# Remainders of four product pairs per chunk formed by an accumulating DMA in a three-layer feature-crossing kernel

**Profiler page.** One profiled execution on the slowest core, in us unless ns is written; L12 is line 12 of the kernel. 1 busy time (PEld: TensorE's weight loads), 2 busy tenths in 40 slices (PEclk: granted clock), 3 DMA queues, 4 the chain that ended last, 5 costly groups with the idle time before them and its releaser, 6 DMA issues.

```text
span 2479.4 us, 32883 instructions
## 1 busy us (share of the span) xinstructions
PE 2387.7 (96%) x8972; PEld 1624.7 (66%) x8972; DVE 2267.2 (91%) x2004; ACT 1459.4 (59%) x1738; POOL 2137.3 (86%) x1379
## 2 busy tenths in 40 slices
PE   0889999999999999999999999999999999999999
PEld 0556666666666666666666766666666666666666
DVE  1789999999999989999998999999999999999997
ACT  1456665665656656665655656656565665656654
POOL 6599999889988888998888988898898889988864
PEclk9999999999999999999999999999999999999999
DMA  2847666666756757666666756757666666756751
GB/s 91 287 156 232 224 201 200 205 214 204 252 181 203 240 166 230 217 201 205 205 218 200 229 190 191 243 189 231 215 200 208 205 215 204 252 173 198 243 176 49
DMA packets 277471, 504.67 MB, mean 204 GB/s; under 512 B 24737, under 2 KB 35505, under 8 KB 277185
## 3 DMA queue, kind: packets, MB, share of 16 engines
q1 hardware_dynamic: 256960, 499.02, 60.9%
q0 software_dynamic: 20480, 5.28, 1.6%
HBM read 478.66 MB, written 25.57 MB: 203 GB/s over the span
## 4 chain that ended last, share of the span: by engine, by line
PE 88%; POOL 7%; issue 3%; DMA 1%; DVE 1%; ACT 0%; POOLq 0%; SPq 0%; ACTq 0%
PE acc L827 84%; POOL loP L475 3%; POOL emb L465 3%; PE misc L867 1%; PE misc L875 1%; PE misc L868 1%; PE misc L836 1%; PE misc L882 0%; DMA rot<-x_scratch 0%; DVE zP L742 0%; DMA x_scratch<-x0T 0%; ACT hiD L588 0%; DVE zD L746 0%; DVE loD L754 0%; DMA emb<-in_tbl,ids_sb 0%
## 5 line engine op out<-in xcount | busy, mean ns | idle before, releaser
L475 POOL TENSOR_TENSOR loP<-zP,hiP 128x1024 fp32r<-128x1024 f32 (+1 forms) x576 | 1375.0, 2398 | 149.5 <-PE acc L827 94.2
L827 PE MATMUL acc<-zF,wF 128*128 128x512 f32 (+2 forms) x1920 | 902.1, 595 | 0.0
L583 ACT ACTIVATE hiP<-zP 128x1024 fp32r<-128x1024 f32 (+1 forms) x576 | 609.5, 1058 | 349.0 <-DVE zP L742 233.7
L588 ACT ACTIVATE hiD<-zD 128x1024 fp32r<-128x1024 f32 x448 | 459.6, 1026 | 540.2 <-DVE zD L746 317.4
L465 POOL DMA_INDIRECT emb<-in_tbl,ids_sb x640 | 608.5, 951 | 168.9 <-issue 150.0
L754 DVE TENSOR_TENSOR loD<-zD,hiD 128x1024 fp32r<-128x1024 f32 x448 | 548.0, 1223 | 76.1 <-ACT hiD L588 70.3
L827 PEld LDWEIGHTS acc<-zF,wF 128*128 128x128 f32 (+2 forms) x1920 | 361.3, 189 | 285.1 <-issue 247.4
L827 PE MATMUL acc<-hiP,wL 128*128 128x512 f32 (+1 forms) x1152 | 530.6, 461 | 3.4 <-ACT hiP L583 3.4
L827 PE MATMUL acc<-hiP,wH 128*128 128x512 f32 (+1 forms) x1152 | 454.2, 394 | 0.0
L827 PE MATMUL acc<-loP,wH 128*128 128x512 f32 (+1 forms) x1152 | 408.2, 436 | 19.7 <-POOL loP L475 19.6
L827 PE MATMUL acc<-hiD,wL 128*128 128x512 f32 x896 | 403.1, 450 | 4.4 <-ACT hiD L588 4.3
(11 more groups left out here) (73 smaller groups left out, 2142.7 us busy)
## 6 DMA issues: line engine op xcount, KB each, us to landing
bcB<-x_scratch SPq DMA_DIRECT2D x192, 1024.0 KB, 5.4
bcA<-x_scratch SPq DMA_DIRECT2D x128, 1024.0 KB, 7.9
rot<-x_scratch SPq DMA_DIRECT2D x64, 1792.0 KB
x_scratch<-x0T SPq DMA_DIRECT2D x64, 390.0 KB
rep<-x_scratch SPq DMA_DIRECT2D x192, 78.0 KB
emb<-in_tbl,ids_sb POOLq DMA_INDIRECT x640, 2.4
bcA<-in_w_rows SPq DMA_DIRECT2D x2, 1280.0 KB, 9.1
wt<-in_W_top SPq DMA_DIRECT2D x2, 512.0 KB, 10.9
```

Of the source, the lines that this page charges most:

```text
L475: nc.gpsimd.tensor_tensor(loP[:rows, n % RPL, :, :], zP[:rows, n % RPZ, :, :], hiP[:rows, n % RPH, :, :].bitcast(F32), ALU.subtract).then_ ...
L583: nc.scalar.activation(hiP[:rows, n % RPH, :, :], zP[:rows, n % RPZ, :, :], ACT.Copy).then_inc(s_hiP, 1)
L588: nc.scalar.activation(hiD[:rows, n % RDH, :, :], zD[:rows, :, :], ACT.Copy).then_inc(s_hiD, 1)
L827: mm = nc.tensor.matmul(acc[:, layer, :], w, x, start=begin and t == 0, stop=end and t == len(terms) - 1)
```

**Old kernel.**

| | before |
|---|---|
| median of 3 runs | 2481.14 us (2480.16 to 2483.42) |
| profiled execution, its span | 2481.22 us, 2479.4 us |
| TensorE matmul, weight load | busy 96%, 66% |
| VectorE | 91% |
| GpSimd | 86% |
| ScalarE | 59% |
| chain that ended last | PE 88%, POOL 7%, issue 3%, DMA 1%, DVE 1% |
| one gather issue on GpSimd | 951 ns, 640 of them |
| one rounding on ScalarE (P, D) | 1058 ns, 1026 ns |
| a 1,024 KB load of bcB, issue to landing | 5.4 us median |

**Task.**

```python
x0 = xk = e                                   # [2048, 39, 16]
for idx, (W, b) in enumerate(params):         # W: [39, k, 128], k = 39, 64, 64
    z = jnp.einsum('bhd,bkd,hks->bsd', x0, xk, W) + b[None, :, None]
    z = jax.nn.relu(z)
    if idx != 2:
        xk = z[:, :64, :]
        direct.append(z[:, 64:, :])
    else:
        direct.append(z)
z = jnp.sum(jnp.concatenate(direct, axis=1), axis=-1)
h = jnp.concatenate([z, dense_ctx], axis=1)
h = jnp.maximum(h @ W_top1 + b_top1, 0.0)
h = jnp.maximum(h @ W_top2 + b_top2, 0.0)
y = h @ W_top3
```

**Modification.** Per chunk the pairs are 9 P, 7 D and 8 F before (7.5 pairs of F, as one of them has a single tile), and 6 P, 7 D, 7 F (6.5) and 4 of a new kind A after. For A, ScalarE writes the rounded product `hiA` and then the negated rounded product into `loA`, GpSimd issues a DMA that adds the product `zA` to `loA`, and TensorE waits for its landing. `zA` and `loA` have two slots, `hiA` has one; `zP` and `hiP` go from three slots to two. The orders of all engines and the places of the gathers are new. The scratch area for GpSimd's DMA descriptors is set to 8,192 bytes.

```diff
--- before.py
+++ after.py
@@ -35,38 +35,39 @@
 
 VECTOR = {
     "0": "PFPF",
-    "H": "DPlDPlDFFl",
-    "1": "PDPFlFDPlDPFl",
+    "H": "DAlDAlPDFl",
+    "1": "DFPAlFDPlDAlF",
     "T": "PDFl",
 }
 
 
 TENSOR = (
-    "0h0 top1 top2 0h1 0h3 dense 0l0 Hh0 Hh1 Hh2 Hl0 0h2 0l2 Hl2 Hh3 Hh4 Hh5 Hl1 top3 half0 Hl4 Hh6 "
-    "1h1 1h3 1h0 Hl3 1h4 1h2 1l0 1l1 1h6 1h5 half1 1l5 1l2 1h9 1h7 1l6 1l7 1h8 1l8 Th2 Th0 Tl0 Th1 "
-    "Tl1"
+    "0h0 0l0 0h1 dense 0h3 Hh1 Hh0 top2 Hl0 0h2 Hh2 0l2 top1 Hh3 Hh5 Hh6 Hl2 Hh4 half0 1h1 top3 Hl5 "
+    "Hl4 Hl1 1h0 1h3 1l0 1h2 1h5 1h4 half1 1l5 Hl3 1l2 1h6 1h7 1h9 1h8 Th0 1l7 1l6 1l3 Th2 1l8 Tl0 "
+    "Th1 Tl1"
 ).split()
 
 
 SCALAR_AT = {
-    "top2": ("H", 3),
+    "maps2": ("H", 1),
+    "embD": ("H", 6),
+    "maps0": ("1", 0),
+    "maps1": ("0", 1),
+    "top1": ("1", 5),
+    "top2": ("1", 1),
+    "rep": ("T", 0),
     "top3": ("1", 4),
-    "embD": ("1", 0),
-    "top1": ("1", 5),
-    "maps2": ("H", 2),
-    "maps0": ("H", 5),
-    "maps1": ("0", 1),
-    "rep": ("T", 0),
-    "half0": ("1", 2),
+    "dense": ("H", 4),
     "half1": ("1", 7),
-    "dense": ("H", 2),
+    "half0": ("1", 1),
 }
 POOL_AT = {
     "finish2": ("H", 1),
-    "add01": ("H", 0),
+    "add01": ("H", 1),
     "add2": ("H", 1),
 }
-RF, RPZ, RPH, RPL, RDH, RDL = 2, 3, 3, 2, 2, 2
+RF, RPZ, RPH, RPL, RDH, RDL = 2, 2, 2, 2, 2, 2
+RA = 2
 COPIES = 5
 EARLY_FIELDS = 32
 WARM = 10
@@ -77,20 +78,20 @@
 
 
 SLOTS = [
-    2, 1, 0, 2, 1, 0, 0, 0, 3,
-    2, 0, 1, 2, 4, 1, 0, 0, 2,
-    2, 0, 0, 0, 4, 0, 0, 2, 0,
-    1, 2, 1, 1, 0, 2, 0, 0, 3,
+    2, 1, 2, 3, 0, 2,
+    3, 2, 2, 2, 1, 3,
+    3, 0, 0, 0, 0, 3,
+    4, 0, 0, 1, 2, 3,
 ]
-LATE_SLOTS, EARLY_FROM = 19, 22
+LATE_SLOTS, EARLY_FROM = 14, 16
 EARLY = sum(SLOTS[EARLY_FROM:])
 
 KINDS = {seg: VECTOR[seg].replace("l", "") for seg in SEGMENTS}
 PAIRS = {seg: [(kind, KINDS[seg][:p].count(kind)) for p, kind in enumerate(KINDS[seg])] for seg in SEGMENTS}
-COUNT = {kind: {seg: KINDS[seg].count(kind) for seg in SEGMENTS} for kind in "FDP"}
-BEFORE = {kind: {seg: sum(COUNT[kind][x] for x in SEGMENTS[:SEGMENTS.index(seg)]) for seg in SEGMENTS} for kind in "FDP"}
-PER_STEP = {kind: sum(COUNT[kind].values()) for kind in "FDP"}
-AHEAD = {kind: COUNT[kind]["0"] + COUNT[kind]["1"] for kind in "FDP"}
+COUNT = {kind: {seg: KINDS[seg].count(kind) for seg in SEGMENTS} for kind in "FDPA"}
+BEFORE = {kind: {seg: sum(COUNT[kind][x] for x in SEGMENTS[:SEGMENTS.index(seg)]) for seg in SEGMENTS} for kind in "FDPA"}
+PER_STEP = {kind: sum(COUNT[kind].values()) for kind in "FDPA"}
+AHEAD = {kind: COUNT[kind]["0"] + COUNT[kind]["1"] for kind in "FDPA"}
 PARTS = [x for x in TENSOR if x[0] in LAYER]
 ENDS = {layer: [(x[0], x[1], int(x[2:])) for x in PARTS if LAYER[x[0]] == layer] for layer in range(3)}
 
@@ -128,6 +129,9 @@
         zP = sb("zP", [P, RPZ, 2, CHUNK])
         hiP = sb("hiP", [P, RPH, 2, CHUNK], F32R)
         loP = sb("loP", [P, RPL, 2, CHUNK], F32R)
+        zA = sb("zA", [P, RA, 2, CHUNK])
+        hiA = sb("hiA", [P, 2, CHUNK], F32R)
+        loA = sb("loA", [P, RA, 2, CHUNK], F32R)
         hiD = sb("hiD", [P, RDH, 2, CHUNK], F32R)
         loD = sb("loD", [P, RDL, 2, CHUNK], F32R)
 
@@ -197,6 +201,13 @@
         s_mulF = sem("s_mulF")
         s_mulP = sem("s_mulP")
         s_mulD = sem("s_mulD")
+        s_mulA = sem("s_mulA")
+        s_hiA = sem("s_hiA")
+        s_minusA = sem("s_minus_hiA")
+        s_beginA = sem("s_addition_begun")
+        s_loA = [sem(f"s_loA{slot}") for slot in range(RA)]
+        s_highA = sem("s_hiA_used")
+        s_usedA = sem("s_usedA")
         s_hiP = sem("s_hiP")
         s_hiD = sem("s_hiD")
         s_loP = sem("s_loP")
@@ -233,6 +244,10 @@
             def count(self, kind, local):
                 return PER_STEP[kind] * STEPS * self.b + local
 
+            def count_in_slot(self, n):
+
+                return PER_STEP["A"] * STEPS // RA * self.b + n // RA
+
             def steps(self):
 
                 return self.b * STEPS + self.k
@@ -269,7 +284,7 @@
         def multiplied(st, seg, pos):
 
             kind, i = PAIRS[seg][pos]
-            return {"F": s_mulF, "D": s_mulD, "P": s_mulP}[kind], st.count(kind, st.n(kind, seg, i) + 1)
+            return {"F": s_mulF, "D": s_mulD, "P": s_mulP, "A": s_mulA}[kind], st.count(kind, st.n(kind, seg, i) + 1)
 
         def multiplied2(st, slot):
 
@@ -475,6 +490,15 @@
                 nc.gpsimd.tensor_tensor(loP[:rows, n % RPL, :, :], zP[:rows, n % RPZ, :, :],
                                         hiP[:rows, n % RPH, :, :].bitcast(F32), ALU.subtract).then_inc(s_loP, 1)
 
+            def low_by_dma(st, seg, i):
+
+                n = st.n("A", seg, i)
+                rows = P if LAYER[seg] else ROWS0
+                pool.wait_ge(s_minusA, st.count("A", n + 1))
+                pool.sem_inc(s_beginA, 1)
+                pool.dma_start(loA[:rows, n % RA, :, :], zA[:rows, n % RA, :, :], accum_op=ALU.add
+                               ).then_inc(s_loA[n % RA], 16)
+
             def finish2(b):
 
                 pool.wait_ge(s_out[2], STEPS * b + STEPS)
@@ -490,8 +514,11 @@
             for f in range(FIELDS):
                 gather(f, s_early if f < EARLY_FIELDS else s_gather)
             for seg in "01":
-                for i in range(COUNT["P"][seg]):
-                    low(Ahead(), seg, i)
+                for kind, i in PAIRS[seg]:
+                    if kind == "P":
+                        low(Ahead(), seg, i)
+                    elif kind == "A":
+                        low_by_dma(Ahead(), seg, i)
 
             def body(b):
 
@@ -543,17 +570,23 @@
                 for k in range(STEPS):
                     st, slot = Step(b, k, is_tail(b, k)), k * PER_STEP["P"]
                     for seg in SEGMENTS:
-                        lows = COUNT["P"][seg]
-                        for i in range(lows + 1):
+                        def tasks(done):
+
                             for name, at in POOL_AT.items():
-                                if at == (seg, i):
+                                if at == (seg, done):
                                     task(name, k)
-                            if i < lows and st.has(seg):
-                                before_gathers(slot)
-                                low(st, seg, i)
-                                gathers(slot)
-                            if i < lows:
+
+                        tasks(0)
+                        for kind, i in PAIRS[seg]:
+                            if kind == "A" and st.has(seg):
+                                low_by_dma(st, seg, i)
+                            if kind == "P":
+                                if st.has(seg):
+                                    before_gathers(slot)
+                                    low(st, seg, i)
+                                    gathers(slot)
                                 slot += 1
+                                tasks(i + 1)
 
             run(pool, body)
 
@@ -582,6 +615,13 @@
                     wait_count(act, s_usedP, st.count("P", n + 1 - RPH))
                     nc.scalar.activation(hiP[:rows, n % RPH, :, :], zP[:rows, n % RPZ, :, :],
                                          ACT.Copy).then_inc(s_hiP, 1)
+                elif kind == "A":
+                    act.wait_ge(s_mulA, st.count("A", n + 1))
+                    wait_count(act, s_highA, st.count("A", n))
+                    nc.scalar.activation(hiA[:rows, :, :], zA[:rows, n % RA, :, :], ACT.Copy).then_inc(s_hiA, 1)
+                    wait_count(act, s_usedA, st.count("A", n + 1 - RA))
+                    nc.scalar.activation(loA[:rows, n % RA, :, :], zA[:rows, n % RA, :, :], ACT.Copy,
+                                         scale=-1.0).then_inc(s_minusA, 1)
                 else:
                     act.wait_ge(s_mulD, st.count("D", n + 1))
                     wait_count(act, s_usedD, st.count("D", n + 1 - RDH))
@@ -592,7 +632,7 @@
 
                 seg, _, pos = ENDS[layer][-1]
                 kind, i = PAIRS[seg][pos]
-                act.wait_ge({"F": s_usedF, "D": s_usedD, "P": s_usedP}[kind], st.count(kind, st.n(kind, seg, i) + 1))
+                act.wait_ge({"F": s_usedF, "D": s_usedD, "P": s_usedP, "A": s_usedA}[kind], st.count(kind, st.n(kind, seg, i) + 1))
                 src = acc[:, layer, :]
                 if layer < 2:
                     xk, ready = ((xk1, s_xk1), (xk2, s_xk2))[layer]
@@ -740,6 +780,9 @@
                 elif kind == "P":
                     wait_count(dve, s_loP, st.count("P", n + 1 - RPZ))
                     nc.vector.tensor_tensor(zP[:rows, n % RPZ, 0:tiles, :], x0, xk, ALU.mult).then_inc(s_mulP, 1)
+                elif kind == "A":
+                    wait_count(dve, s_loA[n % RA], 16 * st.count_in_slot(n))
+                    nc.vector.tensor_tensor(zA[:rows, n % RA, 0:tiles, :], x0, xk, ALU.mult).then_inc(s_mulA, 1)
                 else:
 
                     wait_count(dve, s_loD, st.count("D", n))
```

(12 more changed lines are left out.)

**Effect.** The kernel now needs 4.2% more time.

The changed kernel takes 2586.19 us (2581.61 to 2590.58) beside 2481.27 us for the kernel before: a ratio of 1.0422, 95% interval 1.0408 to 1.0435. That is 105 us slower, where 19 us less was forecast, and outside the range. The profiled execution has a span of 2588.7 us.

The account below looks back on a forecast made before the run. The prediction took TensorE, busy 96% of the span, to bound the kernel. 2481 us less 23 us saved, with 4 us of new waits, gave 2462 us, in a range of 2440 to 2515 us.

Parts of the forecast that it names:

- TensorE bounds the kernel: Where the change acts, TensorE was said to set the time: busy 96% of the span, 88% of the last-ending chain.
- VectorE's 91%: VectorE's busy share before the change, said to run close behind TensorE; its work was forecast to stay.
- The 23 us saved by trading one plain fp32 pair for a split one: On TensorE, 1.73 us for a plain pair against 1.37 us split: 0.36 us a chunk, 64 times, all on the path.
- the waits for GpSimd would be exchanged for waits on the new remainders: Waits before GpSimd's remainders, 34.1 and 19.6 us, were assumed replaced by waits on new remainders of about the same size.
- 4 us of new waits: Added to the forecast sum after the 23 us saving, leading to 2462 us.
- The main rival: Layer 1's last remainder late, additions slow or behind 1,024 KB loads; TensorE waits 1 us more a chunk: 2522 us; slower 0.30.
- only about 5 us: Time from rounded part to remainder use for layer 1's last product; most remainders were given some 10 us.
- The load on the DMA engines: 256 transfers were forecast to raise the DMA engines' share from 60.9% to 79 to 95%, which fits, but late landings become likelier.
- ScalarE's five extra passes: Five more ScalarE passes of about 1.05 us a chunk, 5.3 of 38.7 us, from a 59% share: room enough.

**Why the prediction was wrong.**

**The cause.** The change puts a DMA into the loop that the kernel turns once a chunk: the last product of layer 1, its remainder, the end of layer 1 on TensorE, the relu, and VectorE's first product of layer 2. The time from the issue of this DMA to its landing has to be covered by other work. For the last remainder of layer 1 it is 4.6 to 4.7 us in three chunks of four and about 9.5 us in the third (medians). The new order covers it with 2.65 us of independent layer-2 work, which before stood behind the end of layer 1 and there gave VectorE and ScalarE the time to begin layer 2. So TensorE reaches this remainder 6.1 to 6.7 us after its issue: enough in three chunks, too little in the third, where most of the waiting for it is. And VectorE, which waited for layer 1's output twice before, now waits for it in every chunk (101 us beside 4 us).

Both sides were measured. With the addition left out, the kernel takes 2561 us instead of 2586; with that work moved back behind layer 1 as well, 2510 us; with the work moved back and the addition kept, 2624 us, with 124 us of waits at the last remainder alone. So of the 105 us lost, the addition and the work moved for it are 76 together. Taken away in this sequence, the addition is 25 of them and the moved work 51; the split is no property of either one, as with the addition in place the moved work saves 38 us (2624 to 2586). Hidden or not, the landing is paid for.

**"TensorE bounds the kernel" held before and ended with the change.** It is busy 96% before and 94% after, but its part of the critical chain fell from 88% to 54%. VectorE's 91% looked like room: 9% of 38.7 us are 3.5 us a chunk. But its work stayed what it was (2267 and 2271 us), and while it waits for layer 1's output it can't prepare TensorE's next products; its share fell to 88% and the kernel became longer.

**The 23 us saved by trading one plain fp32 pair for a split one were priced rightly, as far as the traces show, and are lost in the rest.** The trace after has 256 fp32 products fewer and 384 fp32r products more: 256 x 0.43 - 384 x 0.23 = 22 us.

**The step that failed: that the waits for GpSimd would be exchanged for waits on the new remainders "of about the same size".** TensorE's waits ahead of the layers' parts, counted over the trace from start to start of its instructions, rose from about 30 to about 145 us. These 115 us less the 22 us saved are 93 of the 105 us. The sum allowed 4 us of new waits, and no row stood behind that term. The step looked at who makes a remainder and not at how long it takes: GpSimd's subtraction takes 2.4 us, while the new path has a ScalarE pass of 1.05 us, 0.6 us and more to the issue, and then 4.5 us at the least to the landing.

**The main rival, by which the kernel would become slower, had the right place and was still far too low in all.** It named the last remainder of layer 1, late because additions are slow or queue behind large loads, 1 us more in each chunk, 2522 us in all. TensorE did wait there, 51 us and not 64, and 46 of them in one chunk of four, where the addition comes right behind a load (of 1,792 KB, not 1,024). What was left out is the price already paid for so little wait: the moved work, which the diff showed. The remark that this remainder is used "only about 5 us" after its rounded part was the clue; it wasn't followed to the question of what had been moved to win those 5 us.

**The load on the DMA engines was forecast well, and by itself it cost nothing.** 79 to 95% was forecast, 57.7% + 29.1% = 87% measured. With all transfers issued and TensorE waiting for none, the kernel takes 2555 us, not more than without them (2561 us).

**ScalarE's five extra passes** were held to fit in. Four of them are the negations. Taken away from the kernel that has no additions and the old end of the order, they gave about 7 us: it fell from 2510 to 2502 us. The slots of `zP` and `hiP`, cut from three to two, cost nothing there: 2502 us with either. In the changed kernel itself neither was tried.

**The granted clock is not the cause.** It was 0.989 after and 0.997 before. Of what exceeds TensorE's undisturbed steps, waits included, 19 us lie in stretches at half clock after and 4 us before, so it is 15 of the 115 us at the most.

**What stays open** are the last 20 us or so above the kernel before, with the additions and negations gone and the moved work back (2502 beside 2483 us), and with them the trade's own gain. TensorE there waits about 64 us beside 30 before, 28 of them where layer 0's remainder now stands right behind its rounded part. Moving that part back, tried while the negations were still there, only shifted the wait to layer 2 (2515 beside 2510 us). That the rest lies in the other new places of the lists is likely by elimination, not shown.

**What to carry to other kernels.**

Before a DMA takes over a step between two engines, find the loop that the step lies on, and compare its time from issue to landing, not its share of the queues, with the independent work that can stand in front of its use. Take this time at the very place of the transfer in the queues and not as a median over all: here it was 4.6 us in three chunks and 9.5 us in the other. Then look at where that work stood before: here the work moved to cover one wait uncovered another, and two engines over 90% busy in one loop had nothing spare to move.

**What the hardware showed.**

- In the changed kernel the profile's page gives 6.3 us from issue to landing for an addition of 512 KB within SBUF, as the median of the 128 additions whose landing it identifies (4.5 to 10.8 us). Read from the semaphores' updates, all 256 have a median of 6.7 us, from 4.5 to 12.3 us. A 1,024 KB load of `bcB` from HBM on SyncE's queue kept its 5.4 us in the changed kernel; with the moved work put back it took 7.9 us. The Trainium skill (DMA: Bandwidth & Descriptors, "Anatomy of one DMA — SWDGE (gpsimd) path") gives about 2.0 us and 1 us per 436 KB for a DMA that GpSimd issues. An estimate from that page, with two reads of 512 KB, is 4.4 us: the fastest landings agree, the medians are about 2 us above it.
- The addition takes more of the engines than its bytes say. Share times span, per MB: 0.291 x 2588.7 us less 0.016 x 2479.4 us for the gathers, over 134 MB, is 5.3 us; for the loads it is 0.577 x 2588.7 / 499 = 3.0 us. That is 1.8 times as much. The Trainium skill (Collectives: The Full Stack, "The bandwidth ceiling: the fold count and why AG ≠ RS ≠ AR") says of ReduceScatter that its add needs two source reads, and has AllGather, which only copies, 1.93 times as fast. The kernel here is no collective, but its ratio of 1.8 is near that.
- How long an addition takes to land depends on what is under way. The last one of layer 1 lands 4.6 to 4.7 us after its issue in the first, second and fourth chunk of a block and 9.5 us after it in the third (medians of the changed kernel; 9.3 us with the moved work put back). In the third chunk SyncE first writes the next block's x0 rows to HBM and so issues the 1,792 KB load of `rot` late, 3.7 us ahead of the addition instead of 13 to 17 us. In the 4.6 us from the addition's issue SyncE's queue keeps the DMA engines 93% busy there, and 5 to 6% in the other chunks. That this load holds up the addition is read from the trace; no run moved it.
- After waits of 4 to 5 us of TensorE in the run with the addition kept and the moved work put back, the granted clock was 0.50 (1.2 of 2.4 GHz), and four fp32 products took 3.62 us instead of 1.88 us.
- GpSimd's subtraction takes 2.47 to 2.50 us in the mean in the three kernels that issue additions, and 2.39 to 2.41 us in the others.
